# A convolution, selective-scan and dense-expert block on eight cores: low halves of split operands move between engines

**Profiler page.** One profiled execution on the slowest core, in us unless ns is written; L12 is line 12 of the kernel. 1 busy time (PEld: TensorE's weight loads), 2 busy tenths in 40 slices (PEclk: granted clock), 3 DMA queues, 4 the chain that ended last, 5 costly groups with the idle time before them and its releaser, 6 DMA issues.

```text
span 231.5 us, 3262 instructions; the slowest of 8 cores (229.3 to 231.5 us)
## 1 busy us (share of the span) xinstructions
PE 203.7 (88%) x1087; PEld 115.5 (50%) x1087; DVE 204.2 (88%) x268; ACT 172.6 (75%) x305; POOL 142.4 (61%) x106
## 2 busy tenths in 40 slices
PE   0799987775867899998999879999999999999994
PEld 0356534332323355454565446666666665666652
DVE  3769899999999988898999999999799999985463
ACT  4576786999958404798879568788787896988970
POOL 1420000338899970081589988299796898877970
PEclk9999999999999999999999999999999999999999
DMA  6999309858445207735004050413140000000001
GB/s 135 264 339 276 105 3 275 311 41 247 112 124 94 70 0 203 246 144 181 0 0 153 33 181 10 174 24 157 17 167 1 1 3 0 0 3 0 0 0 33
DMA packets 8049, 23.89 MB, mean 103 GB/s; under 512 B 1090, under 2 KB 5474, under 8 KB 5986
## 3 DMA queue, kind: packets, MB, share of 16 engines
q1 hardware_dynamic: 7890, 23.61, 34.9%
q10 hardware_dynamic: 144, 0.09, 0.1%
HBM read 23.47 MB, written 0.24 MB: 102 GB/s over the span
## 4 chain that ended last, share of the span: by engine, by line
PE 50%; DVE 16%; POOL 11%; issue 10%; DMA 7%; ACT 3%; SPq 0%; DVEq 0%; POOLq 0%
PE ysum L788 7%; PE ysum L784 7%; PE ysum L785 7%; PE pair L757 6%; PE pair L758 6%; PE pair L764 6%; DMA cs<-bc_rows 5%; POOL hc L496 5%; POOL m_lo L541 5%; PE ysum L779 2%; DMA x_all<-x_dram 2%; PE pair L562 2%; DVE y_phase L1027 2%; PE ysum L703 2%; DVE m L1294 2%
## 5 line engine op out<-in xcount | busy, mean ns | idle before, releaser
L541 POOL TENSOR_TENSOR m_lo<-m,m_hi 128x742 f16<-128x742 f32 x47 | 95.1, 2042 | 25.5 <-ACT m_hi L982 17.0
L976 ACT ACTIVATE m<-pair,cols 128x371 f32<-128x371 f32 x126 | 64.5, 580 | 19.4 <-PE pair L764 17.8
L1294 DVE TENSOR_TENSOR m<-m,pair 128x742 f32<-128x742 f32 x60 | 52.8, 918 | 9.8 <-ACT m L976 8.5
L982 ACT CAST m_hi<-m 128x742 f16<-128x742 f32 x57 | 45.6, 817 | 1.7 <-DVE m L1294 1.7
L757 PE MATMUL pair<-x_hi,w_split 128*128 128x371 f16 x126 | 40.0, 321 | 0.0
L758 PE MATMUL pair<-x_hi,w_split 128*128 128x371 f16 x126 | 40.0, 321 | 0.0
L785 PE MATMUL ysum<-m_hi,w_split 128*128 128x371 f16 x120 | 38.3, 320 | 0.0
L784 PE MATMUL ysum<-m_hi,w_split 128*128 128x371 f16 x120 | 38.3, 322 | 0.0
L323 DVE SCALAR_TENSOR_TENSOR w_split<-stage,w_split 128x2048 f16<-128x2048 f32 (+3 forms) x17 | 34.0, 2013 | 0.0
L788 PE MATMUL ysum<-m_lo,w_split 128*128 128x371 f16 x120 | 28.9, 323 | 2.3 <-POOL m_lo L541 2.2
L764 PE MATMUL pair<-x_lo,w_split 128*128 128x371 f16 x126 | 30.2, 321 | 0.1
(11 more groups left out here) (237 smaller groups left out, 308.3 us busy)
## 6 DMA issues: line engine op xcount, KB each, us to landing
stage<-w_dram SPq DMA_DIRECT2D x16, 1024.0 KB, 6.1
cs<-bc_rows SPq DMA_DIRECT2D x12, 185.5 KB, 4.3
x_all<-x_dram SPq DMA_DIRECT2D x8, 187.5 KB, 6.5
mats<-mats_dram SPq DMA_DIRECT2D x1, 688.0 KB, 8.8
bs<-bc_rows SPq DMA_DIRECT2D x3, 185.5 KB, 6.6
w_split<-w_dram SPq DMA_DIRECT2D x4, 128.0 KB, 6.4
tap_rows<-conv_rows_dram SPq DMA_DIRECT2D x1, 384.0 KB
tw<-tok_w_dram SPq DMA_DIRECT2D x1, 320.0 KB, 3.6
```

Of the source, the lines that this page charges most:

```text
L541: pool.tensor_tensor(m_lo[n % SPLIT_BUFS][:], m[n % BUFS][:], m_hi[n % SPLIT_BUFS][:], ALU.subtract).then_inc(signal["m_lo_made"], 1)
L976: act.activation(m[n % BUFS][:, h, :], up_banks(n)[h][:, 0:T], ACT.Gelu, scale=-1 / (XSCALE * WSCALE), bias=col["b1"][:, k:k + 1]).then_in ...
L982: act.copy(m_hi[n % SPLIT_BUFS][:], m[n % BUFS][:]).then_inc(signal["m_hi_made"], 1)
L1294: dve.tensor_tensor(m[n % BUFS][:], m[n % BUFS][:], halves_of(spread_bank[1 - grp % 2][:, 0:T]), ALU.mult).then_inc(signal["m_made"], 1)
```

**Old kernel.**

- time, median of 3 runs: 234.95 us (233.68 to 235.2)
- the profiled execution: its own time: 233.88 us
- its span on the slowest core: 231.5 us
- TensorE matmul busy: 203.7 us (88%)
- VectorE busy: 204.2 us (88%)
- ScalarE busy: 172.6 us (75%)
- GpSimd busy: 142.4 us (61%)
- the chain that ended last, by engine: PE 50%, DVE 16%, POOL 11%, issue 10%, DMA 7%

**Reference program.**

```python
# layer 1: convolution over time, 5 taps, then normalised over batch and time
y = conv(x, W) + b                                   # (8, 371, 128)
h = relu((y - mean(y)) * gamma * rsqrt(var(y) + eps) + beta)

# layer 2: selective scan, 256 inner channels, 16 states
x_in, z = split(layernorm(h) @ in_proj_w.T)
xc = silu(depthwise_conv(x_in, conv_w, 3 taps) + conv_b)
delta, B, C = split(xc @ x_proj_w.T)                 # 1, 16 and 16 columns
delta = softplus(delta @ dt_w.T + dt_b)
state[t] = exp(delta * A) * state[t-1] + delta * xc * B   # for each of 16 states
s = (sum over states of state * C + xc * D) * silu(z)
h = h + (layernorm(s) * ln_g + ln_b) @ out_w.T

# layer 3: 64 experts, all computed; the 42 with the largest router weight count
xt = layernorm(h)
comb = softmax over the top 42 of softmax(xt @ router_w + router_b)
out = h + sum over experts of comb * (gelu(xt @ w1 + b1) @ w2 + b2)
```

**Patch.** GpSimd makes the three tap copies of the projection (from a copy that ScalarE scales), and both halves of part 0, which ScalarE scales in place first. GpSimd also makes the centred output weights (`out_mean`, `out_cc`). TensorE's and ScalarE's making of the low half of part 1 goes, with its two identity matrices; VectorE makes that half, and warm-up matmuls stand where the products stood. ScalarE splits parts 1 and 2 by halves, with the first square ahead of all but one of these. VectorE subtracts B and C straight from PSUM, and ScalarE copies C for the store. In the scan one spreading of B comes before the warm-up. In the expert loop VectorE makes `m_lo` of steps 4 and 7 instead of GpSimd. `in_lo` is made later in VectorE's program.

```diff
@@ constants @@
-DVE_LOWS = [*(PAIRS * g + j for g in range(1, GROUPS - 1) for j in BOUNDARY_LOWS if PAIRS * g + j not in DIRECT),
+FIRST_LOWS = {7: 4, 10: 7}
+DVE_LOWS = [*FIRST_LOWS.values(), *(PAIRS * g + j for g in range(1, GROUPS - 1) for j in BOUNDARY_LOWS if PAIRS * g + j not in DIRECT),
             STEPS - 4, STEPS - 2, STEPS - 1]
-HIGHS = {"act": [0, 1, 2, 4, 5, 6], "dve": [3, *range(8, 16)]}
-LOWS = {"dve": [0, 1, 2, 3, 5, 6, *range(8, 16)], "pool": [4, 7]}
-BY_PRODUCTS, PRODUCT_QUARTERS = [1], 3
+HIGHS = {"act": [1, 2, 4, 5, 6], "dve": [3, *range(8, 16)]}
+LOWS = {"dve": [1, 2, 3, 5, 6, *range(8, 16)], "pool": [0, 4, 7]}
 SCALED_PARTS = [4]
-POOL_PART = 7
+POOL_PARTS = [0, 7]
+SCALED_AT = {0: 0, 4: 2, 7: 3}
...
-WARM_SOFTPLUS, WARM_SCAN, WARM_NORM, WARM_STATISTICS = 3, 4, 9, 12
+WARM_SOFTPLUS, WARM_SCAN, WARM_NORM, WARM_STATISTICS, WARM_CENTRE, WARM_FIRST = 3, 4, 9, 12, 2, 9
...
+        def split_high_half(act, p, h):
+
+            half = slice(HALF_COLS * h, HALF_COLS * h + HALF_COLS)
+            staged(act, p)
+            act.activation(hi_part(p)[:, half], stage[p % STAGES][:, half], ACT.Copy, scale=WSCALE
+                           ).then_inc(signal["w_hi_act" if h else "w_hi_half"], 1)
+
         def split_low(dve, p, first=0, end=4):
 
             at = slice(GROUP_COLS // 4 * first, GROUP_COLS // 4 * end)
-            hi_ready(dve, p)
+            if end > 2:
+                hi_ready(dve, p)
             last = dve.scalar_tensor_tensor(out=split_cols(p, lo_part(p)[:, at]), in0=split_cols(p, stage[p % STAGES][:, at]),
                                             scalar=WSCALE, in1=split_cols(p, hi_part(p)[:, at]),
                                             op0=ALU.mult, op1=ALU.subtract)
             if end == 4:
                 last.then_inc(signal["w_lo_dve"], 1)
 
-        def low_at(p, chunk):
-
-            width = GROUP_COLS // 4
-            return low_bank[chunk][:, 0:width], slice(width * chunk, width * (chunk + 1))
-
-        def low_product(pe, p, chunk):
-            into, at = low_at(p, chunk)
-            hi_ready(pe, p)
-            pe.wait_ge(signal["matrices_made"], 5)
-            pe.matmul(into, scaled_ident[:], stage[p % STAGES][:, at], start=True, stop=False)
-            pe.matmul(into, minus_ident[:], hi_part(p)[:, at], start=False, stop=True).then_inc(signal["low_products"], 1)
-
-        def cast_low(act, p, chunk):
-            source, at = low_at(p, chunk)
-            act.wait_ge(signal["low_products"], PRODUCT_QUARTERS * BY_PRODUCTS.index(p) + chunk + 1)
-            last = act.copy(lo_part(p)[:, at], source)
-            if chunk == PRODUCT_QUARTERS - 1:
-                last.then_inc(signal["w_lo_act"], 1)
+        def pool_cols(p):
+            return SPLIT_COLS if p in DIRECT_PARTS else HALF_COLS
+
+        def scale_half(act, p, h):
+            half = stage[p % STAGES][:, HALF_COLS * h:HALF_COLS * h + pool_cols(p)]
+            staged(act, p)
+            act.activation(half, half, ACT.Copy, scale=WSCALE).then_inc(signal["scaled_made"], 1)
+
+        def pool_high(pool, p, h):
+            half = slice(HALF_COLS * h, HALF_COLS * h + pool_cols(p))
+            pool.wait_ge(signal["scaled_made"], SCALED_AT[p] + h + 1)
+            pool.tensor_copy(hi_part(p)[:, half], stage[p % STAGES][:, half]).then_inc(signal["w_hi_pool"], 1)
+
+        def pool_low(pool, p, h):
+            pool.wait_ge(signal["w_hi_pool"], 2 * POOL_PARTS.index(p) + h + 1)
+            for k in range(2):
+                first = HALF_COLS * h + pool_cols(p) // 2 * k
+                at = slice(first, first + pool_cols(p) // 2)
+                last = pool.tensor_tensor(lo_part(p)[:, at], stage[p % STAGES][:, at], hi_part(p)[:, at], ALU.subtract)
+            if h == 1:
+                last.then_inc(signal["w_lo_pool"], 1)
 
...
@@ -472,6 +481,15 @@
             pool.wait_ge(signal["ones_made"], 1)
             pool.tensor_tensor(center[:], ident, ones_ln[:], ALU.subtract).then_inc(signal["ones_made"], 1)
 
+            pool.wait_ge(signal["in_w_scaled"], 1)
+            pool.wait_ge(signal["rows_in"], 48)
+            for k in range(MIX_TAPS):
+                pool.tensor_tensor(in_T[:, k, :], in_ws[:], tap_rows[:, k * INNER:(k + 1) * INNER], ALU.mult).then_inc(signal["in_T_made"], 1)
+            for h in range(2):
+                pool_high(pool, 0, h)
+                pool_low(pool, 0, h)
+
+            pool.wait_ge(signal["in_lo_made"], 1)
             pool.wait_ge(signal["moments_made"], 1)
             for part in (xn1_hi, xn1_lo):
                 for at in (0, T + 1):
@@ -480,6 +498,11 @@
                 pool.memset(dA[i][:, :, 0:1], 0.0).then_inc(signal["pads_made"], 1)
 
 
+            pool.wait_ge(signal["out_sums_made"], 1)
+            pool.tensor_tensor(out_mean[:], out_sum[:], ones_ln[:, 0:HALVES], ALU.mult).then_inc(signal["out_sums_made"], 1)
+            pool.wait_ge(signal["out_sums_made"], 2)
+            for h in range(HALVES):
+                pool.tensor_tensor(out_cc[:, h, :], out_c[:, h, :], out_mean[:, h:h + 1].broadcast_to([P, DIM]), ALU.subtract).then_inc(signal["out_cc_made"], 1)
             pool.wait_ge(signal["pads_made"], XN_PADS + DECAYS)
             for h, made in enumerate(("dx0_made", "dx1_made")):
                 pool.wait_ge(signal["delta_made"], h + 1)
@@ -523,15 +546,9 @@
 
             pool.wait_ge(signal["x_lo_made"], 1)
             for h in range(2):
-                pool.wait_ge(signal["scaled_made"], len(SCALED_PARTS) + h + 1)
-                half = slice(HALF_COLS * h, HALF_COLS * h + SPLIT_COLS)
-                pool.tensor_copy(hi_part(POOL_PART)[:, half], stage[POOL_PART % STAGES][:, half]).then_inc(signal["w_hi_pool"], 1)
-            for k in range(4):
-                first = HALF_COLS * (k // 2) + SPLIT_COLS // 2 * (k % 2)
-                at = slice(first, first + SPLIT_COLS // 2)
-                pool.wait_ge(signal["w_hi_pool"], k // 2 + 1)
-                last = pool.tensor_tensor(lo_part(POOL_PART)[:, at], stage[POOL_PART % STAGES][:, at], hi_part(POOL_PART)[:, at], ALU.subtract)
-            last.then_inc(signal["w_lo_pool"], 1)
+                pool_high(pool, 7, h)
+            for h in range(2):
+                pool_low(pool, 7, h)
 
             for n in range(STEPS):
                 if n in DVE_LOWS or n in DIRECT:
@@ -614,15 +631,14 @@
 
             pe.wait_ge(signal["ones_made"], 4)
             pe.wait_ge(signal["y_made"], 6)
-            keep_warm(pe, low_bank[0], WARM_STATISTICS)
+            keep_warm(pe, warm_bank, WARM_STATISTICS)
             pe.wait_ge(signal["h1_made"], 1)
             pe.matmul(cen1_bank[:, 0:T], center[:], h1[:], start=True, stop=True).then_inc(signal["cen1_done"], 1)
-            low_product(pe, 1, 0)
+            keep_warm(pe, warm_bank, WARM_CENTRE)
             pe.wait_ge(signal["sq1_made"], 1)
             pe.matmul(var1_bank[:, 0:T], ones_ln[:], sq[:], start=True, stop=True).then_inc(signal["var1_done"], 1)
-            low_product(pe, 1, 1)
+            keep_warm(pe, warm_bank, WARM_FIRST)
             pe.wait_ge(signal["y_made"], 8)
-            low_product(pe, 1, 2)
 
             pe.wait_ge(signal["in_hi_made"], 1)
             pe.wait_ge(signal["in_lo_made"], 1)
@@ -640,7 +656,6 @@
                 last.then_inc(signal["xin_done"], 1)
 
 
-            pe.wait_ge(signal["w_lo_act"], 1)
             for j in range(HALVES):
                 pe.wait_ge(signal["xc_made"], j + 1)
                 step_size = pe.matmul(dt_bank[:, 0:T], col["x_dt"][:, j:j + 1].broadcast_to([P, P]), xc[:, j, :], start=(j == 0), stop=(j == 1))
@@ -684,6 +699,7 @@
             cast(2)
             for n in range(1, C_HEAD):
                 spread_c(n)
+            cast(CASTS)
             pe.wait_ge(signal["c_head"], C_HEAD - 1)
             keep_warm(pe, ysum[1][:, 0:512], WARM_SCAN)
 
@@ -704,7 +720,6 @@
                     if h == HALVES - 1 or n == STATES - 1:
                         last.then_inc(signal["summed"], 1)
 
-            cast(CASTS)
             skip(1)
             for n in range(STATES):
                 if n + CASTS + 1 < STATES:
@@ -851,6 +866,7 @@
             copy_crossed(2)
             act.wait_ge(signal["mats_in"], 16)
             act.wait_ge(signal["gamma_half_made"], 2)
+            act.activation(in_ws[:], mat["in_w"][:, 0:INNER], ACT.Copy, scale=-0.5 * MIXSCALE).then_inc(signal["in_w_scaled"], 1)
             for h in range(HALVES):
 
                 act.activation(out_g[:, h, :], mat["out_w"][:, h * DIM:(h + 1) * DIM], ACT.Copy, scale=ln_g_half[:, h:h + 1]
@@ -861,13 +877,11 @@
             act.activation(z_T[:], mat["in_w"][:, INNER:2 * INNER], ACT.Copy, scale=-0.5).then_inc(signal["matrices_made"], 1)
             for h in range(HALVES):
                 act.activation(diag_d[:, h, :], ident, ACT.Copy, scale=col["d_par"][:, h:h + 1]).then_inc(signal["matrices_made"], 1)
```

(71 more changed lines are left out.)

**Outcome.** The kernel now needs 2.0% more time.

The changed kernel takes 239.47 us (median of 5 runs: 249.64 us once, 239.28 to 239.68 us in the other four), the kernel before 234.23 us (median of 5): a ratio of 1.0197 with a 95% interval of 1.0162 to 1.0232, so about 2% slower. The quotient of the two medians is 1.0224.

What follows compares the result with a forecast made beforehand. It took a VectorE and ScalarE chain to bound the kernel up to 34 us, serial scan and routing to 109 us, then TensorE. Gains of 1.1 + 0.4 + 1.0 = 2.5 us gave 232.4 us, between 230.0 and 235.3.

Steps and rivals of the forecast that it cites:

- two low halves on VectorE free GpSimd; VectorE is full there and gives some back; count 1.0 us of gain: Expert loop, 128 to 138 us: moving two low halves frees GpSimd of over 3 us; 1.0 us counted as gain.
- the 1.1 + 0.4 us ahead of the loop: Before the expert loop: scan starts 1.1 us earlier (0.5 kept plus 0.6), and C stored earlier saves 0.4 us of waits.
- the forecast took off 0.9 us: Before the normalisation: with the square ahead of half of ScalarE's split, the root comes about 0.9 us earlier.
- GpSimd's share of part 0 would stretch: Ahead of the normalisation: GpSimd's part 0 stretches by 2 us beside VectorE, feared as part of the way to 236.5 us.
- the forecast 32.5 us: GpSimd's new work of four subtractions and two casts, 7.8 us in all, runs from 24.7 to 32.5 us.
- 1.5 us earlier: Normalisation's first product could start near 32.9 us, not 34.44; 0.5 us of this is kept.
- The 0.4 us for C stored earlier: Storing C earlier may save 0.4 us of waits more, an estimate.
- the 0.6 us counted: Before the scan: two subtractions from PSUM replace a step of 1.14 us by one near 0.54, gaining 0.6 us.
- The way named to a slower kernel: GpSimd's part 0 stretches, pads before the normalisation and part 3's load come late: 236.5 us; slower by over 1% given 0.12.

**Why the prediction was wrong.**

The forecast was 232.4 us and faster; the kernel took 239.47 us, and the ratio was 1.0197 (1.0162 to 1.0232).

**The main cause.** VectorE's two added low halves (`m_lo` of steps 4 and 7 of the expert loop) pushed its low half of step 10, which it made before the change too, back to 138.8 us, while TensorE came to it at 133.6 us. TensorE stood for 5.2 us, and its granted clock then fell from 1.00 to 0.50. With those two put back on GpSimd the kernel took 233.8 us (one execution); put into the kernel before alone they made it 2.5% slower (1.0097 to 1.0405). It is a fault of order: with the same instructions and eight of VectorE's low halves (steps 10, 18, 19, 26, 34, 35, 42 and 43) moved forward in its program the kernel took 233.06 us, 0.28% less than the kernel before (ratio 0.9959 to 0.9986).

**The step that failed: "two low halves on VectorE free GpSimd; VectorE is full there and gives some back; count 1.0 us of gain".** The first half of it held. The waits for GpSimd in that stretch, 2.2 us before, were gone, and TensorE was ready for step 10's low half at 133.6 us and no longer at 136.3 (0.45 us of it because this execution came to the loop sooner). But the sum took "VectorE is full" for a small discount. A full engine that works in order passes every added microsecond on to all that stands behind. The question was which operand behind is wanted first, and how near its time it was made. The kernel before answers both: VectorE ended step 10's low half at 135.1 us and TensorE began with it at 136.3, 1.2 us later:

```profile
133.62 1.48 DVE L1274 TENSOR_TENSOR m_lo<-m,m_hi 128x742 f16<-128x742 f32 x1
136.28 0.48 PE L788 MATMUL ysum<-m_lo,w_split 128*128 128x371 f16 x2
```

The change took 2.7 us off TensorE's side and put 3.7 us on VectorE's (135.1 to 138.8), though VectorE had come to the loop 0.45 us sooner. With 1.2 us in hand that makes 5.2 us. The 1.0 us of gain was never reached: with the eight low halves moved forward, TensorE's time in the loop was 0.65 us shorter than before (119.05 against 119.70 us, one execution each), and it was not tried what the kernel before gains by the same reordering.

**What the added work cost.** The low half of step 4 took 0.92 us, with GpSimd idle. That of step 7 took 2.20 us, beside GpSimd's own subtractions:

```profile
126.29 2.20 DVE L1276 TENSOR_TENSOR m_lo<-m,m_hi 128x742 f16<-128x742 f32 x1
```

The split of part 8's low half grew from 2.28 to 2.98 us and that of part 9's from 2.72 to 3.07 us. Together the two cost VectorE's program about 4.1 us up to step 10's low half (3.7 us of delay and the 0.45 us by which it had started sooner), and not twice 0.92. The products of the router, which read PSUM, took 0.91 to 0.93 us each, all 60 of them. The Trainium skill, "GPSIMD Engine Reference", section 1 (Specifications), says that GpSimd shares its SBUF interfaces with VectorE, with contention for vector instructions that have two SBUF inputs or run in a two-port mode. The traces agree: 0.92 against 2.20 us for one shape with both inputs in SBUF.

**What was left out: the clock.** A stall of TensorE was priced in no branch of the forecast, and so its second half was missing. The stall filled with 22 matmuls of constants, and nothing else changed, gave 236.65 us: 2.8 us of the loss came from the granted clock of 0.50 behind the stall, and the length of the loop alone says the same (122.75 against 125.52 us). The Trainium skill, "TensorE: Matmul & The Clock Gate", Part 1, names the two levels, 1.2 and 2.4 GHz, and says that inactivity leads to the lower. The traces agree, with 0.50 after 5.2 us of idle and 1.00 again by 146 us.

**The second step that failed: the 1.1 + 0.4 us ahead of the loop.** The profiled execution came to the loop 0.45 us earlier, but that can't be told from scatter: the statistics over the batch were done at 25.87 us against 26.93 us before, and in the five other profiled executions with the same new code there between 25.74 and 26.99 us, in one with the old code at 26.11 us. The lengths from there on tell more. From the end of the statistics to the normalisation's first product it took 7.5 us in both executions with the old code and 8.3 to 9.0 us in the six with the new, where the forecast took off 0.9 us. The forecast had the reason the wrong way round. It feared that GpSimd's share of part 0 would stretch; it ended at 30.8 us, before the forecast 32.5 us, at 1,153 ns for each subtraction of 512 columns where the forecast took 1.35 us (its own scaling, 1,024 ns for 384 columns, gives 1.37). What stretched were VectorE's small steps beside it. The changed kernel's timeline (start, us):

```profile
26.53 1.08 DVE L1083 TENSOR_SCALAR y_cen<-y,mean 128x371 f32<-128x371 f32 x1
...
27.34 1.16 POOL L346 CAST w_split<-stage 128x1024 f16<-128x1024 f32 x1
27.53 0.98 DVE L1087 SCALAR_TENSOR_TENSOR bn_step<-bn_r,veps 128x1 f32<-128x1 f32 x1
...
28.58 2.26 POOL L353 TENSOR_TENSOR w_split<-stage,w_split 128x512 f16<-128x512 f32 x2
28.68 1.06 DVE L1093 SCALAR_TENSOR_TENSOR gain<-bn_step,bn_root 128x1 f32<-128x1 f32 x1
```

and that of the kernel before:

```profile
27.59 0.41 DVE L1080 TENSOR_SCALAR y_cen<-y,mean 128x371 f32<-128x371 f32 x1
...
28.46 0.22 DVE L1084 SCALAR_TENSOR_TENSOR bn_step<-bn_r,veps 128x1 f32<-128x1 f32 x1 [0.46 <-issue]
...
28.85 0.16 DVE L1090 SCALAR_TENSOR_TENSOR gain<-bn_step,bn_root 128x1 f32<-128x1 f32 x1
```

Three steps of 0.79 us in sum took 3.12 us, and within 0.02 us the same in the five other executions with the new code; with the old code both executions had 0.79 us. That GpSimd's new work is the cause is argued from the moments at which they ran, as no run took it away alone. TensorE stood idle for 2.5 us meanwhile, its granted clock was 0.79 over 28 to 36 us, and the matmul of the variance took 1.60 us where it had taken 0.89. The normalisation's first product began at 34.84 us, 0.4 us later than before and not 1.5 us earlier, and the first scan at 47.60 us against 47.24. It was the scan that made up for it: from its first instruction to VectorE's first step behind it took 37.7 and 37.8 us with the old code and 36.9 to 37.0 us in all six executions with the new. GpSimd's waits for transfers of B and C (0.6 and 1.0 us in the kernel before) are gone in all six, and VectorE's last two products there took 1.5 to 1.6 us and not 1.99 and 1.76. The 0.4 us for C stored earlier, an estimate that no row gave, may thus be in there, but no run undid it alone.

**What held.** The two subtractions of B and C from PSUM took 0.55 us each, and the step of 1.14 us was gone: from the first reading of B and C to the scan's parts being ready VectorE took 2.3 us and not 2.9, the 0.6 us counted.

**The way named to a slower kernel** had the right sign and the wrong place. It had GpSimd's part 0 hold up the pads and a load; neither did, and with only the low halves of 4 and 7 back on GpSimd the time was that of the kernel before (233.8 us).

**What to carry to other kernels.**

When an engine is busy without a gap, a piece given to it delays all that stands behind it in its program; look for the first operand behind it that another engine takes soon after it is made, and compare that margin (1.2 us here) with the whole length of the piece beside its neighbours (4.1 us for the two here), not with its length alone. If the margin is too small, first look whether the awaited piece can go ahead of others that nobody waits for yet: its inputs were ready 9 us before, and the reordering alone was worth 6.4 us (239.47 to 233.06 us). A stall of TensorE can cost more than its length: here a wait of 5.2 us brought 2.8 us of slower clock behind it. And before a lead of some tenths of a microsecond at one moment of a trace is put down to a change, look at the same moment in other executions of the same code: here the start of the loop moved by 1.6 us, while the length of the loop kept to 0.1 us between two executions with the same order of pieces.

**What the runs showed of the hardware that was not expected.**

- Small vector operations of 0.16 and 0.22 us (one column) took 1.06 and 0.98 us beside GpSimd's casts and subtractions, and each ended within 0.03 us of the end of a GpSimd instruction: 28.51 us beside the cast that ended at 28.50, 29.74 us beside the first of two subtractions (2.26 us for both) that ended at about 29.71. They looked held until it was over, and not slowed in proportion to their own length. Not every small operation is: `mean` and `veps`, one column each with `mv` as their input, kept 0.21 and 0.14 us beside a GpSimd subtraction at 26.3 us, and `bn_root`, between two of GpSimd's instructions, took its usual 0.15 us. What parts the two kinds was not tested.
- After a stall of 5.2 us the granted clock stood at 0.50 from 138 to about 144 us, although TensorE was busy throughout from 138.8 us on; matmuls of 371 columns began every 0.31 us there and every 0.16 us before and after.
- The lag of VectorE's program did not fade while the engine was full. It went from step 10 to step 18 (5.2 and 4.0 us) and on to steps of groups 4 and 5 (1.5 and 2.1 us) as each was cured, nearly 60 us after it had been made.
